# Column attention of a pair stack: the second group's norm beside the first one's, and x and v in other ring halves at the start

## The diff under test

The second group's layer norm gets buffers of its own (`xn_second`, `second_stats`, ...). GpSimd multiplies and adds its rows as soon as `gn_rows` is there, ahead of and behind the first group's power; VectorE does its statistics and its scaling with the instructions that the first group uses; GpSimd takes its power. The row of scales is now spread twice, into bank 1 for the first norm and into bank 0, from where ScalarE copies `gn_rows` (VectorE did before). The second group's x is transposed into ring1 right behind the first group's z2 and ahead of the first scores; v of the first group goes to ring0, as item 12 instead of 9. The first group's x is copied out by ScalarE (one column of each pair) and VectorE (the other), and so is z2. The sums for the third and fourth group's norm come one tile sooner on VectorE (`late` is gone). Three rows of fillers are one matmul shorter.

```diff
-        AT_START = {("v", 0): 9, ("x", 1): 11}
+        AT_START = {("v", 0): 12, ("x", 1): 11}
...
             # GpSimd
+            pool.wait_ge(gn_step, 7)
+            nc.gpsimd.tensor_tensor(xn_second[:], x_sb[:, TPG:2 * TPG, :], by_channel(gn_rows[:, 0, :]),
+                                    op=ALU.mult).then_inc(second_step, 1)
             pool.wait_ge(norm_stat, 4)
-
             nc.gpsimd.tensor_tensor(ln_rstd[:], ln_var[:], minus_half[:], op=ALU.pow).then_inc(norm_step, 3)
+            pool.wait_ge(second_step, 1)
+            nc.gpsimd.tensor_tensor(xn_second[:], xn_second[:], by_channel(gn_rows[:, 1, :]),
+                                    op=ALU.add).then_inc(second_step, 1)
+            pool.wait_ge(norm_stat, 8)
+            nc.gpsimd.tensor_tensor(second_rstd[:], second_var[:], minus_half[:], op=ALU.pow).then_inc(second_step, 1)
             pool.wait_ge(bo_here, 16)
             pool.wait_ge(bias_ready, 1)
-            pool.wait_ge(gn_step, 7)
-            layer_norm(0, 1)
             each_iteration(pool, iteration)
...
             # ScalarE
+            act.wait_ge(gn_sum, 5)
+            nc.scalar.activation(gn_rows[:].rearrange("p n c -> p (n c)"), bank[0][:, 0:2 * C], ACT.Copy).then_inc(gn_step, 1)
...
                     if first and k == 0:
                         empty("v", 0, 0)
-                        empty("x", 0, 1)
                         act.wait_ge(consts_kept, 2)
...
-            empty("x", 0, 0)
+            item = fill_item("x", 0, 0)
+            act.wait_ge(filled[place(item)], through(0, item))
+            for kind, kept in enumerate((x_zt, x_tz)):
+                copied = nc.scalar.activation(kept[:, 0, 0:2 * P], ring0[:, 0, kind * 2 * P:(kind + 1) * 2 * P], ACT.Copy)
+            copied.then_inc(emptied[place(item)], 1)
             empty("z0", 0, 0)
+            item = fill_item("z2", 0, 0)
+            act.wait_ge(filled[place(item)], through(0, item))
+            nc.scalar.activation(z_sb[:, 0, 3, :], scores[:, 1, :], ACT.Copy).then_inc(emptied[place(item)], 1)
+            empty("x", 0, 1)
             each_iteration(act, iteration)
...
             # VectorE
-                    late = 1 if first and k < TPG else 0
-                    if i == late and not last:
+                    if i == 0 and not last:
                         mean_sum(g + 2)
-                    if i == late + 1 and not last:
+                    if i == 1 and not last:
                         variance_sum(g + 2)
...
-            nc.vector.tensor_copy(gn_rows[:].rearrange("p n c -> p (n c)"), bank[0][:, 0:2 * C]).then_inc(gn_step, 1)
             keep_products()
...
+            dve.wait_ge(second_step, 2)
+            for t in range(TPG):
+                counted = nc.vector.bn_stats(second_stats[:, t, :], xn_second[:, t, :])
+            counted.then_inc(norm_stat, 1)
...
+                counted = nc.vector.bn_aggr(second_mv[:, t, :], second_stats[:, t, :])
...
+            nc.vector.tensor_scalar(second_var[:], second_mv[:, :, 1], LN_EPS, None, ALU.add).then_inc(norm_stat, 2)
 
             dve.wait_ge(bo_here, 16)
             nc.vector.tensor_tensor(tiles, tiles, by_channel(bo_row[:]), op=ALU.add).then_inc(norm_step, 1)
             keep_consts()
-            mean_sum(1)
-            mean(1)
-            variance_sum(1)
-            variance(1)
+            item = fill_item("x", 0, 0)
+            dve.wait_ge(filled[place(item)], through(0, item))
+            for kind, kept in enumerate((x_zt, x_tz)):
+                copied = nc.vector.tensor_copy(kept[:, 0, 2 * P:4 * P], ring0[:, 1, kind * 2 * P:(kind + 1) * 2 * P])
+            copied.then_inc(emptied[place(item)], 1)
+            dve.wait_ge(second_step, 3)
+            for t in range(TPG):
+                scaled = nc.vector.tensor_scalar(xn_thrice[:, t, :, 0:LAST],
+                                                 xn_second[:, t, 0:LAST].unsqueeze(1).broadcast_to([P, 3, LAST]),
+                                                 second_mv[:, t, 0:1], second_rstd[:, t:t + 1], ALU.subtract, ALU.mult)
+            scaled.then_inc(norm_step, 6)
+            nc.vector.tensor_copy(xn_thrice[:, :, 0:3:2, LAST],
+                                  bias_tok[:, TPG:2 * TPG].unsqueeze(2).broadcast_to([P, TPG, 2])).then_inc(norm_step, 1)
+            tiles = x_sb[:, TPG:2 * TPG, :]
+            nc.vector.tensor_tensor(tiles, tiles, by_channel(bo_row[:]), op=ALU.add).then_inc(norm_step, 1)
             item = fill_item("z2", 0, 0)
             dve.wait_ge(filled[place(item)], through(0, item))
-            for row in range(2):
-                copied = nc.vector.tensor_copy(z_sb[:, 0, 2 + row, :], scores[:, row, :])
-            copied.then_inc(emptied[place(item)], 4)
+            nc.vector.tensor_copy(z_sb[:, 0, 2, :], scores[:, 0, :]).then_inc(emptied[place(item)], 2)
...
             # TensorE
-            keep_busy(bank[7], 7)
+            keep_busy(bank[7], 6)
...
+            pe.wait_ge(gn_step, 6)
+            for n in range(2):
+                spread = nc.tensor.matmul(bank[1][:, n * C:n * C + C], gn_fs[0:C, n:n + 1].broadcast_to([C, P]), ident[0:C, 0:C],
+                                          start=True, stop=True)
+            spread.then_inc(gn_sum, 1)
             pe.wait_ge(wT_kept, 2)
-            pe.wait_ge(gn_step, 6)
...
+                elif u == "x" and second:
+                    pe.wait_ge(w_kept, 2)
+                elif u == "v" and at_start:
+                    pe.wait_ge(emptied[0], through(0, fill_item("z0", 0, 0)))
...
                     if first and k == 0:
                         fill("v", 0, 0)
-                        fill("x", 0, 1)
                     for u, n in fills_of(k, last):
                         fill(u, it, n)
 
-            keep_busy(bank[1], 5)
+            pe.wait_ge(gn_step, 7)
+            keep_busy(bank[0], 4)
             fill("x", 0, 0)
             pe.wait_ge(wz_ready, 1)
-            keep_busy(bank[4], 3)
+            keep_busy(bank[4], 2)
             fill("z0", 0, 0)
             fill("z2", 0, 0)
+            fill("x", 0, 1)
             each_iteration(pe, iteration)
```

More of the change, by code:

```diff
@@ L108, in msa_column_attention @@
         first_mv = sb("first_mv", [P, TPG, 2])
+        xn_second = sb("xn_second", [P, TPG, C])
+        second_stats = sb("second_stats", [P, TPG, 6])
+        second_mv = sb("second_mv", [P, TPG, 2])
+        second_var = sb("second_var", [P, TPG])
+        second_rstd = sb("second_rstd", [P, TPG])
         ln_sum = sb("ln_sum", [P, TPG])
@@ L154, in msa_column_attention @@
             sem("gn_turned"), sem("gn_counted"), sem("gn_step"), sem("gn_sum"), sem("gn_pow"))
-        norm_step, norm_stat = sem("norm_step"), sem("norm_stat")
+        norm_step, norm_stat, second_step = sem("norm_step"), sem("norm_stat"), sem("second_step")
         filled = [sem("filled0"), sem("filled1")]
@@ L375, in empty @@
                 item, b, g = fill_item(u, it, n), n % 2, GPI * it + n
-                done, at_start = emptied[place(item)], isinstance(it, int) and it == 0 and n == 0
+                done = emptied[place(item)]
                 src = RING[place(item)]
@@ L384, in empty @@
                                                       src[:, :, kind * 2 * P:(kind + 1) * 2 * P], ACT.Copy)
-                    copied.then_inc(done, 2 if at_start else 1)
+                    copied.then_inc(done, 2 if isinstance(g, int) and g == 1 else 1)
                 elif u[0] == "z":
@@ L587, in _ @@
             tiles = x_sb[:, 0:TPG, :]
-            nc.vector.tensor_tensor(xn[:], tiles, by_channel(bank[0][:, 0:C]), op=ALU.mult).then_inc(norm_step, 1)
+            nc.vector.tensor_tensor(xn[:], tiles, by_channel(bank[1][:, 0:C]), op=ALU.mult).then_inc(norm_step, 1)
             dve.wait_ge(norm_step, 1)
-            nc.vector.tensor_tensor(xn[:], xn[:], by_channel(bank[0][:, C:2 * C]), op=ALU.add).then_inc(norm_step, 1)
+            nc.vector.tensor_tensor(xn[:], xn[:], by_channel(bank[1][:, C:2 * C]), op=ALU.add).then_inc(norm_step, 1)
             dve.wait_ge(norm_step, 2)
@@ L610, in _ @@
                                   bias_tok[:, 0:TPG].unsqueeze(2).broadcast_to([P, TPG, 2])).then_inc(norm_step, 1)
+            dve.wait_ge(second_step, 2)
+            for t in range(TPG):
+                counted = nc.vector.bn_stats(second_stats[:, t, :], xn_second[:, t, :])
+            counted.then_inc(norm_stat, 1)
+            dve.wait_ge(norm_stat, 5)
+            for t in range(TPG):
+                counted = nc.vector.bn_aggr(second_mv[:, t, :], second_stats[:, t, :])
+            counted.then_inc(norm_stat, 1)
+            dve.wait_ge(norm_stat, 6)
+            nc.vector.tensor_scalar(second_var[:], second_mv[:, :, 1], LN_EPS, None, ALU.add).then_inc(norm_stat, 2)
             dve.wait_ge(bo_here, 16)
@@ L707, in fill @@
                 into, done = RING[place(item)], filled[place(item)]
+                second = isinstance(it, int) and it == 0 and n == 1
```

(10 more changed lines are left out.)

## The program it belongs to

```python
def _gn(v, G=32, eps=1e-05):          # x viewed as [..., G, C // G]
    m = jnp.mean(g, axis=(1, 2, 4), keepdims=True)
    s = jnp.var(g, axis=(1, 2, 4), keepdims=True)
    return ((g - m) / jnp.sqrt(s + eps)).reshape(v.shape)

# attention, on _gn(x); R = 96, S = 64, C = 64, H = 8, AC = 32
x = jnp.swapaxes(msa_act, -2, -3)
bias = (1000000000.0 * (mask - 1.0))[..., :, None, None, :]
x = _layernorm(x, ln_g, ln_b)
gate = jax.nn.sigmoid((x @ wg + bg).reshape(*shp, H, AC))
q = (x @ wq).reshape(*shp, H, AC) * factor
k = (x @ wk).reshape(*shp, H, AC)
v = (x @ wv).reshape(*shp, H, AC)
aff = jnp.einsum('brshc,brthc->brhst', q, k) + bias
w = jax.nn.softmax(aff, axis=-1)
out = jnp.einsum('brhst,brthc->brshc', w, v) * gate
out = out.reshape(*shp, H * AC) @ wo + bo
# result: x_in + swapaxes(out, -2, -3)
```

## Baseline

| what | before |
|---|---|
| median of 3 runs | 195.84 us (194.09 to 196.26) |
| the profiled execution's own time | 193.29 us |
| its span | 191.5 us |
| PE busy | 170.4 us (89%) |
| DVE busy | 129.8 us (68%) |
| ACT busy | 98.0 us (51%) |
| POOL busy | 82.0 us (43%) |
| mean granted TensorE clock | 0.95 |

### One profiled run, no edit

How to read it: one execution, slowest core, us unless ns; L and a number is a source line. 1 busy time by engine, 2 the same in 40 slices (tenths; PEclk the granted TensorE clock), 3 DMA queues, 4 the chain that set the end, 5 groups by cost and what they waited for, 6 DMA issues and landing times.

```text
span 191.5 us, 9938 instructions
## 1 busy us (share of the span) xinstructions
PE 170.4 (89%) x4095; PEld 115.4 (60%) x4095; DVE 129.8 (68%) x349; ACT 98.0 (51%) x176; POOL 82.0 (43%) x117
## 2 busy tenths in 40 slices
PE   7889955769999999999999999999999999998772
PEld 2566433358477586675775857667667577586451
DVE  0465460715968968688688696895869867799651
ACT  0303235614676475666755766657566675561500
POOL 8412482480564633926547347364492531010110
PEclk9996699966999999999999999999999999999995
DMA  5920000000001001001010010000100101000011
GB/s 142 238 29 3 0 0 0 5 0 3 3 7 29 6 3 33 3 1 27 0 27 0 3 27 0 18 9 0 27 0 0 27 0 31 3 13 21 0 31 33
DMA packets 3942, 3.85 MB, mean 20 GB/s; under 512 B 1472, under 2 KB 3392, under 8 KB 3920
## 3 DMA queue, kind: packets, MB, share of 16 engines
q1 hardware_dynamic: 3248, 2.69, 6.1%
q10 hardware_dynamic: 640, 0.81, 1.8%
q0 software_dynamic: 32, 0.03, 0.1%
HBM read 1.96 MB, written 1.57 MB: 18 GB/s over the span
## 4 chain that ended last, share of the span: by engine, by line
PE 67%; DVE 10%; issue 9%; POOL 4%; DMA 4%; ACT 2%; ACTq 1%; DVEq 1%; POOLq 0%
PE ring L701 12%; PE scores L844 11%; PE work L783 9%; PE work L767 7%; PE ring L734 7%; PE work L792 5%; PE ring L803 5%; PE ring L722 4%; DMA x_sb<-in_x 4%; DVE att L493 2%; DVE shifts L554 2%; DVE out_sum L516 2%; PE ring L634 2%; POOL xn_thrice L308 2%; DVE row_max L544 1%
## 5 line engine op out<-in xcount | busy, mean ns | idle before, releaser
L544 DVE TENSOR_REDUCE row_max<-scores 128x8 f32<-128x512 f32 x48 | 33.2, 691 | 37.9 <-PE scores L844 37.6
L410 ACT ACTIVATE probsT<-ring 128x512 f32<-128x512 f32 x48 | 28.7, 598 | 38.1 <-PE ring L803 38.1
L554 DVE TENSOR_TENSOR shifts<-scores,row_max 128x512 f32<-128x512 f32 x48 | 33.0, 687 | 1.7
L844 PE MATMUL scores<-z_sb,x_tz 64*64 64x256 f32 x192 | 31.6, 404 | 1.6 <-DVE z_sb L622 1.5
L783 PE MATMUL work<-v_sb,probsT 64*64 64x33 f32 x1504 | 31.1, 219 | 0.4 <-issue 0.4
L844 PE MATMUL scores<-z_sb,x_zt 64*64 64x256 f32 x192 | 31.4, 405 | 0.0
L388 ACT ACTIVATE z_sb<-ring 128x512 f32<-128x512 f32 x46 | 25.0, 595 | 8.7 <-PE ring L701 8.7
L767 PEld LDWEIGHTS work<-wo_sb,gated 64*64 64x64 f32 x768 | 19.1, 137 | 17.0 <-issue 14.9
L783 PEld LDWEIGHTS work<-v_sb,probsT 64*64 64x64 f32 x1504 | 28.3, 137 | 1.1 <-issue 0.9
L286 POOL TENSOR_TENSOR x_sb<-x_sb,out_sum 128x256 f32 (+1 forms) x11 | 8.1, 735 | 45.6 <-DVE out_sum L516 45.6
L701 PE MATMUL ring<-x_zt,wz 64*128 64x512 f32 x46 | 24.8, 618 | 1.9 <-ACT x_tz L383 1.5
(11 more groups left out here) (122 smaller groups left out, 302.0 us busy)
## 6 DMA issues: line engine op xcount, KB each, us to landing
out_y<-x_sb SPq DMA_DIRECT2D x22, 64.0 KB, 2.0
x_sb<-in_x ACTq DMA_DIRECT2D x2, 256.0 KB, 4.6
x_sb<-in_x SPq DMA_DIRECT2D x2, 256.0 KB, 5.7
x_sb<-in_x SPq DMA_DIRECT2D x2, 128.0 KB, 6.3
x_sb<-in_x ACTq DMA_DIRECT2D x2, 128.0 KB, 6.9
out_y<-x_sb SPq DMA_DIRECT2D x4, 32.0 KB, 2.2
wqk_in<-in_L_conv_wq SPq DMA_DIRECT2D x1, 64.0 KB, 6.9
wqk_in<-in_L_conv_wk SPq DMA_DIRECT2D x1, 64.0 KB, 7.0
```

What stands on the lines that cost most here:

```text
L410: nc.scalar.activation(probsT[:, kn % 2, :, :, :].rearrange("p r q s -> p r (q s)"), RING[place(item)][:, :, 0:2 * P], ACT.Exp).then_inc(e ...
L544: nc.vector.reduce_max(maxima, by_head, axis=AXIS.X).then_inc(max_ready, 1)
L554: nc.vector.tensor_tensor(shifts[:, k % 2, :, :, :].rearrange("p q h t -> p h q t"), by_head, maxima.unsqueeze(3).broadcast_to([P, 2, HP, S]),
L844: done = nc.tensor.matmul(scores[r * S:r * S + S, h2, 0:HP * S].rearrange("p (q t) -> p q t", q=HP), X_TOK[h2][rows, b, c:c + S], z_sb[row ...
```

## Measured

New time over old: 0.9547, so faster.

| what | before | after |
|---|---|---|
| median of 4 runs each | 195.29 us (194.09 to 196.26) | 185.36 us (184.64 to 186.87) |
| the profiled execution's own time | 193.29 us | 185.08 us |
| its span | 191.5 us | 183.3 us |
| PE busy | 170.4 us (89%) | 167.1 us (91%) |
| mean granted TensorE clock | 0.95 | 0.969 |

The ratio is 0.9547, 95% interval 0.9496 to 0.9598: 8.8 us or 4.5% faster. The two medians lie 9.9 us apart, and the spans of the two profiled executions 8.2 us.

The account below looks back on a forecast made before the run. No engine is full in the start-up, where a chain of small steps crosses GpSimd, VectorE and TensorE; later tiles are bound by TensorE. 5.3 us plus 1.2 for the clock gives 195.84 - 6.5 = 189.3 us, range 186.6 to 192.4.

Parts of the forecast that it names:

- First scores: Start-up, TensorE: the halved copies let the first scores start near 26.1 us instead of 26.5.
- Second tile's scores: Start-up, TensorE: with only v and one product ahead, they should start near 28.9 us, 3.4 us earlier.
- the late norm: Start-up: the second group's norm left GpSimd at 27.70 us; started at about 16, it should end near 24.4.
- Third group's x: TensorE's start-up wait of 2.93 us for the third group's norm: about 1 us stays, 1.9 us more goes.
- GpSimd is free sooner: Start-up, third group's norm: GpSimd is free of the second norm 3.5 us earlier, one reason for the 1.9 us.
- The clock's second fall: Behind the third norm's wait: a denser start may avoid the fall, about 2.5 us, under even odds, counted 1.2.
- The rival: Start-up: fewer fillers, longer VectorE queue, clock falls, GpSimd and VectorE slowing each other; 197 us; slower by over 1%: 0.04.

## Afterwards

### Why the prediction was right in direction and too small

The main cause of the measured 8.8 us: TensorE's waits in the start-up are gone, 3.3 us of them by the second group's x standing ahead of the first scores with v in the other half of the PSUM ring, and 2.55 us by the earlier sums for the third group's norm; and a fall of TensorE's clock behind these waits, worth 2.1 us, is gone with them. The steady part is untouched: the lead over the kernel before is 8.94 us at the sixth tile's scores and 8.84 at the last tile's. By the two traces the parts are:

- **First scores 0.95 us earlier** (26.47 to 25.52). The prediction gave 0.4, from sharing the copies. The trace shows 0.42 us by the start of the z products (23.01 to 22.59) and 0.53 behind them, where VectorE had copied two rows of z in 1.29 us and now ScalarE and VectorE copy one each in 0.61 and 0.69. These 0.5 us too few are one mis-sized term. How much of it most executions keep is open: four kernels of the experiments have the changed kernel's program up to the z products, and in their traces an earlier fall of the clock, during the folding of the weights, lasted about 10 us and not 7 (last section); their first scores started between 26.91 and 27.38 us.
- **Second tile's scores a further 3.33 us** (5.86 us behind the first ones, now 2.53). The prediction had 3.4 us for both steps together, measured 4.28. Its sum counted the right work, v and one product, but it named the late norm as what the second scores waited for. That step failed: with the early norm kept, x put back behind the first scores and v put back into the ring half of x, the distance was 5.86 us again. What held x there was ScalarE's copy of v out of the shared half, and behind it the copy of x. With v in the other half but x behind it the distance was 4.86 us, so 1.0 us is the ring half and 2.3 us the place.
- **What the early norm itself is for.** With it, the shared copies and the shorter filler rows alone (places of x and v, and sums, as before) the kernel took 0.9939 of the time before (0.9894 to 0.9984), and the stretch from the first scores to the third group's x was 13.71 us in both traces. With the new places of x and v alone (norm and sums as before) it took 0.9874 (0.9815 to 0.9933): TensorE waited 2.48 us ahead of the first scores for the second group's norm. With both, and only the sums late, 0.9723 (0.968 to 0.9767). The shares 0.6% and 1.3% don't add up to 2.8%: one part opens the place that the other needs, and in the traces the clock fell behind the third group's x with either part alone and not with both.
- **Third group's x.** The prediction gave 1.9 us for it beyond the second scores' gain, expecting 1 us of the 2.93 us of wait to stay. 0.38 us stayed, so the step was 2.55 us by the waits. With the sums alone put back late in the changed kernel the wait was 2.92 us and the stretch from the first scores to that x 2.53 us longer, so the earlier sums are the whole step. That GpSimd is free sooner, the prediction's other reason, gave nothing by itself (the 13.71 us above). The term was too small by 0.65 us.
- **The clock's second fall.** The prediction put 2.5 us on its staying away and counted 1.2, at under even odds. It did stay away, and that was worth 2.1 us: with matmuls on zeros (fillers) put into the wait for the third x in the kernel before, and nothing else, the clock stayed at 1.00, the transposes took 0.71 us instead of 1.12 and the next two tiles 5.60 us instead of 7.31, and the kernel took 0.9863 of the time (0.981 to 0.9916). The 0.9 us too few here are the largest single miss.

Together 0.95 + 3.33 + 2.55 + 2.1 = 8.9 us by the sixth tile, where the prediction summed to 6.5; the misses are 0.9 at the first two scores, 0.65 at the third x and 0.9 on the clock. All four terms had the right sign and all were sized or weighed low. They do not explain the whole distance to the measured 185.36 us, which lies 1.2 us below the range of 186.6 to 192.4: 195.84 - 8.9 = 186.9 would still be inside it. The rest is the figure that the sum started from. The 195.84 us are a median of three executions; 26 more of the same kernel have medians of 194.39 and 194.59 us, and 194.4 - 8.9 = 185.5. That part of the miss is chance and says nothing of the mechanism.

The rival, a slower kernel by fewer fillers, a new fall of the clock and VectorE and GpSimd in each other's way, did not come as a whole. Its parts cannot be called absent: the fall during the folding of the weights was longer in four of the five traces with the new start-up, and whether the shorter rows of fillers lengthen it was not tested. VectorE's scaling of the first group's x did take 1.73 us instead of 1.34, started 0.55 us sooner, while GpSimd's addition for the second norm ran beside it from 18.11 to 18.83; the next step starts at 19.84 instead of 19.99, so some 0.4 us went there. It took 1.73 or 1.74 us in all five traces with the new start-up and 1.34 in the three with the old one, and 1.33 or 1.34 for the second group's in the same traces; that the overlap is the reason was not tested by itself.

Why the clock stayed up is shown only in part. The second fall was there in the kernel before and in that with the early norm alone, which have both the 1.3 us waits around the second x and the 2.9 us wait for the third; it was also there with the new places of x and v alone, which has a 2.5 us wait ahead of the first scores and the 2.9 us one. It was not there with only the two waits of 1.3 us, nor with only that of 2.9, nor with the last filled by matmuls on zeros. So each of these was enough by itself, in one profiled execution each. Only for the fillers do the other executions speak as well (mean clock 0.969 to 0.974 in four, 0.941 to 0.963 in 26 of the kernel before). With the sums alone put back late the three executions without a trace had 0.950 to 0.961, so there the fall may have come in some of them.

### What to carry to other kernels

Here a start-up gained by order before it gained by speed: ask of every item that is ready early which place in TensorE's program and which buffer it can use, since making it ready earlier gave nothing (13.71 us from the first scores to the third group's x, with it and without) until it stood in a gap. When an item waits, look at the end times of all that could release it: the profile named GpSimd for a wait of 1.29 us, and ScalarE's copy out of the shared ring half was the last to end. Where several short waits stand ahead of a fall of the clock, price the waits and the fall apart, by filling one wait with work that nobody reads; here waits that were removed carried another 2.1 us behind them.

### What the runs showed of the hardware that was not expected

The first fall of the clock, during the folding of the weights, did not last equally long in equal programs. The changed kernel and the one with its third group's sums late run the same program up to the first scores. Windows of the second, from the start us to the end us, the clock in the third column from the right:

```profile
16.00:20.00 4.00, 3.52 (x23) 1.53 (x23) 2.82 (x15) 1.33 (x6) 2.05 (x3) 0.50 0.02 4
20.00:22.00 2.00, 1.85 (x18) 1.09 (x18) 1.82 (x13) 0.66 (x2) 0.72 (x1) 0.50 0.00 0
22.00:24.00 2.00, 1.63 (x5) 0.90 (x6) 2.00 (x8) 0.00 (x0) 0.39 (x1) 0.50 0.01 4
24.00:26.40 2.40, 2.40 (x14) 0.89 (x12) 0.17 (x1) 1.12 (x3) 1.45 (x2) 0.55 0.00 0
```

And of the changed kernel:

```profile
20.00:24.00 4.00, 3.64 (x28) 1.88 (x28) 3.83 (x20) 0.90 (x3) 1.12 (x1) 0.78 0.01 2
24.00:26.40 2.40, 1.95 (x44) 1.52 (x44) 1.01 (x3) 2.31 (x5) 1.45 (x2) 1.00 0.00 0
```

At 0.50 the array runs at the lower of its two levels, 1.2 GHz, and at 1.00 at 2.4 GHz. In the one the z products ran at 1.2 GHz, 1.05 us each instead of 0.59, and the first scores started at 27.28; in the other the clock was back before them, and they started at 25.52. That is 1.76 us between executions with no difference in the program up to there, and it is of the size of the spread of the times (194.09 to 196.26 before, 184.64 to 186.87 after). Of the five traces with this start-up four have the longer fall (first scores at 26.91, 27.28, 27.33 and 27.38 us); the three with the start-up of the kernel before all have the shorter one. The Trainium skill, "TensorE: Matmul & The Clock Gate", Part 1, says that the same kernel can show a different number of slow matmuls from run to run; these two traces agree with it. Starts in two traces of this kernel are therefore to be compared from a common event on, here the first scores, and an effect under 2 us needs more than one execution.
